# Masked attention with residual norm: full-width fp32 matmuls written as pairs of 64 columns, and one conversion a tile later

## The chip, the cores and the metric

One core of a Trainium2 chip. The time is the device time of one execution in microseconds (us). The core has TensorE (PE, matmuls; PEld is its weight loads), VectorE (DVE), ScalarE (ACT), GpSimd (POOL) and SyncE (SP, which here only issues DMAs). They run their own instruction queues in order and wait for each other through semaphores.

## The reference

Eight graphs of 1024 nodes with 256 features, each with its own random adjacency mask (a node is connected with a chance of 1 in 128). Four heads of 64, single precision throughout:

```
q, k, v = split_heads(x @ Wq), split_heads(x @ Wk), split_heads(x @ Wv)
sim  = einsum('bhid,bhjd->bhij', q, k) * 64 ** -0.5
sim  = where(adj[:, None], sim, -finfo.max)
attn = softmax(sim, axis=-1)
out  = einsum('bhij,bhjd->bhid', attn, v) -> (b, n, 256)
result = layernorm(x + out @ Wo + bo)        # over 256 features, eps 1e-5
```

## The kernel before

The work goes in 16 phases: eight batches b, and in each the pair of heads pp = 0 and pp = 1 (s = 2b + pp). Inside a phase, eight tiles j of 128 keys against all 1024 queries, as two halves f of 512. Per tile and half, PE forms the scores of both heads (line 299, three products of rounded high and low parts with 64 contraction rows each, two heads at once in the two halves of the array's rows) and adds minus the row's maximum (line 303). VectorE adds the transposed mask in PSUM (line 439). ACT takes the exponential (line 613) into one of four probability buffers. PE multiplies it with the values (line 315): for each head a stationary of 64 columns, the two heads side by side in the array's columns. POOL adds up the probabilities of the eight tiles (line 803); PE sums them over partitions at the start of the next phase (line 353, also pairs of 64 columns).

The maxima are found one phase ahead: per tile and half, PE forms the rounded scores the other way round (line 325), VectorE adds the mask and takes the maximum (line 460). At the end of a phase VectorE has 16 columns of maxima in two places of the tile m (128 x 80); PE transposes m with a transpose instruction (line 330) and VectorE and ACT place the rows in mrow (lines 474 and 628), which line 303 reads.

The rest is spread as extras over the tiles by an order that is written out by hand (`phase_order`), and which PE, VectorE and ACT all follow. A tile is: maxima, scores of half 0, scores of half 1, maxima, attention of the tile before, extras, and last a conversion. The extras of pp = 0 are values 3 (tile 1), four projections for the next batch (tiles 2 to 5), outputs 0 and 1 (tile 6) and 2 (tile 7); of pp = 1 projections in tiles 1, 2, 4 and 7 and values 0 and 1 in tiles 3 and 5, and the layer norm's scaling on ACT. The transposition of m and output 3 or values 2 open a phase. The first batch has no outputs, the last no projections or values.

A projection (`project`, line 335) is two fp32 matmuls of a full 128-column stationary with 512 moving columns into one bank; `values` (line 343) and `output` (line 363) are four with 256 moving columns, two into each half of a bank. Each fp32 matmul shows as two records of PE.

Six PSUM banks go round in a ring in the written order (`BankRing`): maxima and scores take two each, every extra one. So a projection's bank is free only when the exponential that read it six banks earlier is done.

The adjacency arrives as bytes, 256 rows at a time, and ACT turns it into 0 or minus 2^100 in bf16 (`convert`, line 602): four conversions for the plain and four for the transposed mask in each batch. The order has a conversion at the end of tiles 0, 2, 4 and 6; the one in tile 0 is the fourth of its kind. Three byte buffers go round; SP's load waits for the conversion three back, and SP issues all loads and stores in one order.

At the start of a phase ACT has, behind the exponentials of tile 0: two copies of the last phase's attention (line 676), two of the row sums (line 653), logarithm and exponential for the reciprocal (lines 617 and 619), and then the conversion of tile 0. POOL's order in a phase: two low parts for the next phase (line 767), the sum of tile 1, the small steps of the layer norm (lines 776 to 787, pp = 1 only), the normalisation of the last phase (lines 754 to 761), the sums of tiles 2 to 7, and in pp = 1 the bias for y (line 814).

Of the kernel before, what the change touches and what calls it, by code (L numbers as in the profile page):

```python
# [12 lines left out]

P = 128
HALF = 512
BIG = 2.0 ** 100
EPS = 1e-5

# [2 lines left out]


def phase_order(pp):

    begin = {0: [("v", 2)], 1: [("o", 3)]}[pp]
    extra = {
        0: {1: [("v", 3)], 2: [("prj", 0)], 3: [("prj", 1)], 4: [("prj", 2)], 5: [("prj", 3)], 6: [("o", 0), ("o", 1)], 7: [("o", 2)]},
        1: {1: [("prj", 0), ("agg", 0)], 2: [("prj", 1)], 3: [("v", 0), ("scale", 0)], 4: [("prj", 2), ("scale", 2)],  # L30
            5: [("v", 1), ("scale", 4)], 6: [("scale", 6)], 7: [("prj", 3)]},
    }[pp]
    after = {0: {7: [0, 1]}, 1: {0: [2, 3]}}[pp]
    order = [("mt", 0)] + begin
    for j in range(8):
        order += [("max", (j, 0)), ("s", (j, 0)), ("s", (j, 1)), ("max", (j, 1))]
        order += [("st", c) for c in after.get(j, [])]
        order += [("att", j - 1)] if j else [("att_before", 7), ("raw", 0), ("l", 0), ("l", 1)]
        order += extra.get(j, [])
        if j % 2 == 0:  # L40
            order.append(("conv", j))
    return order


ORDERS = [phase_order(0), phase_order(1)]


# [30 lines left out]
def masked_attention_residual_norm(nc, xt, x, adj, adjt, wq, wk, wv, wo, bo, out):  # L78
    B, N, D = x.shape
    H = 4  # L80
    DH = D // H
    PAIRS = H // 2
    T = N // P
    KT = D // P
    SCALE = DH ** -0.5
    RING = 4
    assert T == 8 and KT == 2 and DH == 64 and PAIRS == 2 and N == 2 * HALF

# [7 lines left out]
    with ExitStack() as ctx:  # L96
        def sb(name, shape, dt=F32):
            return ctx.enter_context(nc.sbuf_tensor(name, shape, dt))

        def psum(name, shape):  # L100
            return ctx.enter_context(nc.psum_tensor(name, shape, F32))

        def sem(name):
            return ctx.enter_context(nc.semaphore(name))

        w_sb = [sb(f"w{n}", [P, KT, D]) for n in ("q", "k", "v", "o")]
        bias_row = sb("bias_row", [P, D])
        ident = sb("ident", [P, P])
# [11 lines left out]
        xt_sb = sb("xt_sb", [P, KT, N])  # L120
# [12 lines left out]
        ot = sb("ot", [P, PAIRS, N])  # L133
# [1 line left out]
        rsum = sb("rsum", [P, N])  # L135
        y = sb("y", [P, T, D])
        mx = sb("mx", [P, T, 2, 2])
        m = sb("m", [P, DH + 2 * T])
        stats = sb("stats", [P, T, 6])
        mv = sb("mv", [P, T, 2])  # L140
        near = sb("near", [P, T])
# [4 lines left out]

        all_banks = [psum(f"ps{i}", [P, HALF]) for i in range(6)]
        ot_ps = psum("ot_ps", [P, 2, HALF])

# [4 lines left out]
        S = {n: sem(n) for n in names.split()}  # L154
# [5 lines left out]
        def n_unit(s, j, f, h):  # L160
            return s * 32 + (4 * j + 2 * f + h + 1)
# [4 lines left out]
        def n_max(s, i, f, h):  # L166
            return s * 32 + (4 * i + 2 * f + h + 1)
# [4 lines left out]
        def n_row(s):  # L172
            return s * 4 + 4
# [4 lines left out]
        def n_four(b, c):  # L178
            return b * 4 + (c + 1)

        def n_conv(b, c, transposed):
            return b * 8 + (4 * transposed + c + 1)
# [39 lines left out]
        def _(sp):  # L222
# [7 lines left out]
            def load_xt(b, f):  # L230

                if b > 0:
                    sp.wait_ge(S["prj_full"], n_prj(b * 2 - 1, 2 * f + 1))
                    sp.wait_ge(S["v_full"], n_four(b - 1, 2 * f + 1))
                fs = slice(f * HALF, (f + 1) * HALF)
                sp.dma_start(xt_sb[:, :, fs], xt_v[b][:, :, fs]).then_inc(xt_in[f], 16)
# [40 lines left out]
        def _(pe):  # L277
            ring = BankRing(all_banks)

            def take(kind, idx, b, pp):  # L280
                banks = []
                for bank, before in ring.take(kind, idx, b, pp):
                    if before is not None:
                        pe.wait_ge(*bank_free(*before))
                    banks.append(bank)
                return banks

            def scores(s, r, j, f, banks):
# [4 lines left out]
                if j == 0 and f == 1:  # L293
                    pe.wait_ge(S["mrow1_done"], n_row(s))
                js, fs = slice(j * P, (j + 1) * P), slice(f * HALF, (f + 1) * HALF)
                for keys, queries in ((hi[r][1], hi[r][0]), (hi[r][1], lo[r][0]), (lo[r][1], hi[r][0])):
# [8 lines left out]
            def attend(s, pp, j):  # L305
# [4 lines left out]
                for f in range(2):  # L310
                    pe.wait_ge(S["p_ready"], n_unit(s, j, f, 1))
                    fs = slice(f * HALF, (f + 1) * HALF)
                    for h in range(2):
# [13 lines left out]

            def rows(s, bank):
                pe.wait_ge(S["m_done"], s * 2 + 2)
                nc.tensor.transpose(bank[0:DH + 2 * T, 0:P], m[:], ident[:]).then_inc(S["mt_full"], 1)  # L330

            def project(pp, k, bank):
                which, f = k % 2, k // 2
                for kt in range(KT):
                    last = nc.tensor.matmul(bank[:], w_sb[which][:, kt, pp * P:(pp + 1) * P],  # L335
                                            xt_sb[:, kt, f * HALF:(f + 1) * HALF], start=(kt == 0), stop=(kt == KT - 1))
                last.then_inc(S["prj_full"], 1)

            def values(c, bank):
                for t in range(2):  # L340
                    j = 2 * c + t
                    for kt in range(KT):
                        last = nc.tensor.matmul(bank[:, t * D:(t + 1) * D], xt_sb[:, kt, j * P:(j + 1) * P],  # L343
                                                w_sb[2][:, kt, :], start=(kt == 0), stop=(kt == KT - 1))
                last.then_inc(S["v_full"], 1)

            def row_sums(s, f, bank, after):
# [11 lines left out]
            def output(c, bank):  # L359
                for t in range(2):  # L360
                    i = 2 * c + t
                    for kt in range(KT):
                        last = nc.tensor.matmul(bank[:, t * D:(t + 1) * D], ot[:, kt, i * P:(i + 1) * P],  # L363
                                                w_sb[3][:, kt, :], start=(kt == 0), stop=(kt == KT - 1))
                last.then_inc(S["o_full"], 1)

            def body(b, par, first, last):
# [58 lines left out]
            for c in range(4):  # L426
                bank, = take("o", c, B, 0)
# [162 lines left out]
        def _(act):  # L590
            ring = BankRing(all_banks)

            def convert(b, c, transposed):
                n = n_conv(b, c, transposed) - 1
                act.wait_ge(adj_in[n % 3], 16 * (n // 3 + 1))
                if b > 0:
                    if transposed:
                        act.wait_ge(S["masked"], n_unit(b * 2 - 1, 2 * c + 1, 1, 1))
                    else:
                        act.wait_ge(S["max_red"], n_max(b * 2 - 1, 2 * c + 1, 1, 1))  # L600
                dst = (mask_t if transposed else mask_n)[:, 2 * c:2 * c + 2, :]
                nc.scalar.activation(dst, adj_u8[n % 3][:], ACT.Copy, bias=-BIG, scale=BIG).then_inc(S["conv"], 1)  # L602

# [74 lines left out]
            def body(b, par, first, last):  # L678
                for pp in range(2):
                    s, r = b * 2 + pp, 2 * par + pp  # L680
                    for kind, idx in ORDERS[pp]:
                        if kind == "conv":
                            if idx == 0 and not (first if pp == 0 else last):
                                convert(b if pp == 0 else b + 1, 3, pp == 0)
                            elif idx == 0 and first and pp == 0:
                                convert(0, 3, True)
                            elif idx > 0 and not last:
                                convert(b + 1, idx // 2 - 1, pp == 1)
                            continue
                        if not present(kind, pp, first, last):  # L690
                            ring.skip(kind)
                            continue
                        banks = [bank for bank, _ in ring.take(kind, idx, b, pp)] if kind in BANKS_OF else []
                        if kind == "s":
                            exp(s, *idx, banks)
                        elif kind == "mt":
                            rows(s, banks[0])
                        elif kind == "prj":
                            high_part(s + 2, (r + 2) % 4, idx, banks[0])
                        elif kind == "v":  # L700
                            values(b + pp, idx, banks[0])
                        elif kind == "l":
                            row_sums(s - 1, idx, banks[0])
                        elif kind == "raw":
                            raw_step(s - 1, 1 - pp, b, first)
                        elif kind == "agg":
                            deviation(b - 1, slice(0, T), b)
                        elif kind == "scale":
                            scale(b - 1, slice(idx, idx + 2))
# [139 lines left out]
```

## Time and profile before

| | |
|---|---|
| median of 3 runs | 920.1 us (919.29 to 921.13) |
| profiled execution | 917.38 us, span 915.7 us |
| busy: PE, PEld | 861.1 us (94%), 452.9 us (49%) |
| busy: DVE, ACT, POOL | 734.3 us (80%), 600.3 us (66%), 742.9 us (81%) |
| granted TensorE clock, mean | 0.990 |
| DMA | 43.97 MB, 48 GB/s on average |

Busy is time with at least one instruction of the engine running, and matmuls overlap, so a PE that is busy 94% isn't at its peak. A busy share is a mean over stages with different limits. In a timeline a row is a run of equal instructions: start, time from the first start to the last end, engine, line, operation, tiles, shape and count, and in brackets the idle time of that engine ahead of it with what ended it. `128*128 128x512` is a full-width stationary with 512 moving columns, `128*64` one of 64 columns, `64*128` one with 64 contraction rows. The end of a matmul is modelled and lies after the start of the next, so the distance between starts is what a matmul costs.

### The profile page before, as it was taken

The numbers are of one execution on the slowest core, as the hardware profiler recorded it, in microseconds if no ns is written. First come the engines' busy times: TensorE is split into PE (matmuls) and PEld (weight loads), VectorE is DVE, ScalarE is ACT, GpSimd is POOL, SyncE is SP. The second block draws the span as 40 slices with busy tenths as digits, with TensorE's granted clock in tenths as the row PEclk, the third lists the DMA queues.
The fourth block names the chain that finished last, engine by engine and source line by source line (L and its number), as shares of the span: only waits on it lengthen the run. The fifth ranks groups of instructions, "written<-read, shape, count | busy, mean of one in ns | idle before, by whom it ended". The sixth has DMA issues, their size and how long they took to land.

```text
span 915.7 us, 13406 instructions
## 1 busy us (share of the span) xinstructions
PE 861.1 (94%) x4504; PEld 452.9 (49%) x4504; DVE 734.3 (80%) x1776; ACT 600.3 (66%) x970; POOL 742.9 (81%) x269
## 2 busy tenths in 40 slices
PE   6789999999999999999999999999999999999874
PEld 2444455454554545455554545545555455556333
DVE  2888787888878978789787888779887797788686
ACT  4666667647776567756786577765777656763651
POOL 2247799986999789996999969998699969999603
PEclk9899999999999999999999999999999999999998
DMA  4210021100230004100041001300032000200021
GB/s 155 81 47 24 12 67 50 37 22 24 74 100 24 13 24 138 47 24 12 13 140 46 24 12 59 127 24 13 24 108 66 24 23 15 90 1 1 1 93 46
DMA packets 39826, 43.97 MB, mean 48 GB/s; under 512 B 1744, under 2 KB 35664, under 8 KB 39760
## 3 DMA queue, kind: packets, MB, share of 16 engines
q1 hardware_dynamic: 39760, 43.13, 14.9%
q8 instruction: 37, 0.61, 0.3%
q14 instruction: 29, 0.24, 0.1%
HBM read 34.73 MB, written 8.39 MB: 47 GB/s over the span
## 4 chain that ended last, share of the span: by engine, by line
PE 59%; DVE 23%; ACT 7%; POOL 6%; issue 3%; DMA 1%; SPq 0%; ACTq 0%; DVEq 0%; POOLq 0%
PE ot_ps L315 15%; PE ps L335 12%; PE ps L299 11%; DVE ps L460 10%; DVE ps L439 7%; PE ps L325 7%; PE ps L343 6%; POOL psums L803 4%; PE ps L303 4%; ACT probs L613 4%; PE ps L363 3%; ACT mask_n L602 2%; DVE stats L490 2%; PE ps L353 2%; ACT mask_t L602 1%
## 5 line engine op out<-in xcount | busy, mean ns | idle before, releaser
L460 DVE CUSTOM_DVE_ANT_0 ps<-ps,mask_n 128x512 f32<-128x512 f32 x512 | 342.6, 714 | 141.3 <-PE ps L325 141.3
L803 POOL TENSOR_TENSOR psums<-psums,probs 128x2048 f32<-128x2048 f32 x90 | 410.7, 4563 | 30.3 <-ACT probs L613 20.8
L613 ACT ACTIVATE probs<-ps 128x512 f32<-128x512 f32 x512 | 279.7, 595 | 145.7 <-DVE ps L439 135.8
L439 DVE TENSOR_TENSOR ps<-ps,mask_t 128x512 f32<-128x512 f32 x512 | 322.5, 698 | 8.1 <-PE ps L303 8.1
L315 PE MATMUL ot_ps<-probs,v_sb 128*64 128x512 f32 x1024 | 248.5, 606 | 0.0
L299 PE MATMUL ps<-staged 64*128 64x512 f32 x1536 | 225.3, 396 | 10.0 <-ACT probs L613 8.5
L299 PEld LDWEIGHTS ps<-staged 64*128 64x128 f32 x1536 | 145.7, 185 | 48.6 <-ACT probs L613 17.2
L325 PE MATMUL ps<-staged 64*128 64x512 f32 x512 | 121.2, 467 | 7.1 <-ACT probs L613 3.2
L803 POOL TENSOR_TENSOR psums<-probs 128x2048 f32<-128x2048 f32 x15 | 68.8, 4584 | 72.0 <-ACT probs L613 72.0
L315 PEld LDWEIGHTS ot_ps<-probs,v_sb 128*64 128x64 f32 x1024 | 62.3, 136 | 107.7 <-issue 105.3
L325 PEld LDWEIGHTS ps<-staged 64*128 64x128 f32 x512 | 51.4, 183 | 109.2 <-issue 62.2
L303 PE MATMUL ps<-mrow,sel 64*128 64x512 f32 x512 | 103.3, 392 | 0.0
L767 POOL TENSOR_TENSOR staged<-plain,staged 128x1024 fp32r<-128x1024 f32 x32 | 75.2, 2372 | 19.9 <-ACT staged L641 19.9
L639 ACT COPY plain<-ps 128x512 f32<-128x512 f32 x64 | 37.5, 586 | 81.2 <-PE ps L335 77.5
L335 PE MATMUL ps<-xt_sb,wq 128*128 128x512 f32 x128 | 65.1, 632 | 11.1 <-DMA xt_sb<-in_xt_dram 5.8
L460 DVE DVE_READ_ACCUMULATOR2_ANT mx<- 128x1 f32 x512 | 72.4, 141 | 0.0
L343 PE MATMUL ps<-wv,xt_sb 128*128 128x256 f32 x256 | 64.7, 397 | 7.3 <-ACT probs L613 7.2
L602 ACT ACTIVATE mask_n<-adj_u 128x2048 bf16<-128x2048 uint8 x32 | 60.9, 1902 | 7.3 <-DMA adj_u<-in_adj_dram 7.3
L363 PE MATMUL ps<-wo,ot 128*128 128x256 f32 x256 | 61.7, 393 | 3.5 <-DVE ot L573 3.5
L335 PE MATMUL ps<-xt_sb,wk 128*128 128x512 f32 x128 | 63.7, 620 | 0.0
L343 PEld LDWEIGHTS ps<-wv,xt_sb 128*128 128x128 f32 x256 | 47.1, 194 | 32.3 <-ACT probs L613 26.0
L602 ACT ACTIVATE mask_t<-adj_u 128x2048 bf16<-128x2048 uint8 x32 | 60.7, 1899 | 0.0
(66 smaller groups left out, 654.5 us busy)
## 6 DMA issues: line engine op xcount, KB each, us to landing
xt_sb<-in_xt_dram SPq DMA_DIRECT2D x16, 512.0 KB, 3.7
adj_u<-in_adj_dram SPq DMA_DIRECT2D x32, 256.0 KB, 3.2
adj_u<-in_adjt_dram SPq DMA_DIRECT2D x32, 256.0 KB, 2.7
y<-in_x_dram SPq DMA_DIRECT2D x8, 1024.0 KB, 5.7
out_dram<-y SPq DMA_DIRECT2D x16, 512.0 KB, 2.9
wq<-in_wq_dram SPq DMA_DIRECT2D x1, 256.0 KB, 2.7
wk<-in_wk_dram SPq DMA_DIRECT2D x1, 256.0 KB, 4.5
wv<-in_wv_dram SPq DMA_DIRECT2D x1, 256.0 KB, 3.0
```

The source lines that it names most:

```text
L299: nc.tensor.matmul(banks[h][:], keys[own, js], queries[own, fs], start=keys is hi[r][1] and queries is hi[r][0], stop=False)
L303: nc.tensor.matmul(banks[h][:], sel[own], mrow[own, fs], start=False, stop=True).then_inc(S["st_full"], 1)
L315: last = nc.tensor.matmul(ot_ps[h * DH:(h + 1) * DH, f], v_sb[:, j, c:c + DH], probs[j % RING][:, h, fs], start=(j == 0), stop=(j == T - 1))
L325: nc.tensor.matmul(banks[h][:], hi[r][0][own, i * P:(i + 1) * P], hi[r][1][own, f * HALF:(f + 1) * HALF], start=True, stop=True).then_inc( ...
L335: last = nc.tensor.matmul(bank[:], w_sb[which][:, kt, pp * P:(pp + 1) * P], xt_sb[:, kt, f * HALF:(f + 1) * HALF], start=(kt == 0), stop=( ...
L343: last = nc.tensor.matmul(bank[:, t * D:(t + 1) * D], xt_sb[:, kt, j * P:(j + 1) * P], w_sb[2][:, kt, :], start=(kt == 0), stop=(kt == KT ...
L363: last = nc.tensor.matmul(bank[:, t * D:(t + 1) * D], ot[:, kt, i * P:(i + 1) * P], w_sb[3][:, kt, :], start=(kt == 0), stop=(kt == KT - 1))
L439: nc.vector.tensor_tensor(out=banks[h][:], in0=banks[h][:], in1=mask_t[:, j, f * HALF:(f + 1) * HALF], op=ALU.add).then_inc(S["masked"], 1)
L460: nc.vector.tensor_tensor_reduce(out=banks[h][:], in0=banks[h][:], in1=mask_n[:, i, f * HALF:(f + 1) * HALF], scale=1.0, scalar=-3.0e38, o ...
L602: nc.scalar.activation(dst, adj_u8[n % 3][:], ACT.Copy, bias=-BIG, scale=BIG).then_inc(S["conv"], 1)
L613: nc.scalar.activation(probs[j % RING][:, h, f * HALF:(f + 1) * HALF], banks[h][:], ACT.Exp, scale=SCALE).then_inc(S["p_ready"], 1)
L803: nc.gpsimd.tensor_tensor(out=psums[:], in0=(probs[0] if j == 1 else psums)[:], in1=probs[j % RING][:], op=ALU.add).then_inc(S["sum_done"], 1)
```

## The change

Projections, values, outputs and the transposition of m are each written as two matmuls with a 64-column half of the stationary, into partitions 0 to 63 and 64 to 127 of the same bank, with the same moving columns. The transposition becomes a plain matmul with the identity, and m grows from 80 to 128 columns. The conversion at the end of tile 0 moves to the end of tile 1; those of tiles 2, 4 and 6 stay.

```diff
+COLUMNS = (slice(0, 64), slice(64, 128))
@@ phase_order
-        if j % 2 == 0:
-            order.append(("conv", j))
+        if j in (1, 2, 4, 6):
+            order.append(("conv", j // 2))
@@
-        m = sb("m", [P, DH + 2 * T])
+        m = sb("m", [P, P])
@@ rows, on PE
-                nc.tensor.transpose(bank[0:DH + 2 * T, 0:P], m[:], ident[:]).then_inc(S["mt_full"], 1)
+                for half in COLUMNS:
+                    last = nc.tensor.matmul(bank[half, 0:P], m[:, half], ident[:], start=True, stop=True)
+                last.then_inc(S["mt_full"], 1)
@@ project
                 for kt in range(KT):
-                    last = nc.tensor.matmul(bank[:], w_sb[which][:, kt, pp * P:(pp + 1) * P],
-                                            xt_sb[:, kt, f * HALF:(f + 1) * HALF], start=(kt == 0), stop=(kt == KT - 1))
+                    for half in COLUMNS:
+                        last = nc.tensor.matmul(bank[half], w_sb[which][:, kt, pp * P + half.start:pp * P + half.stop],
+                                                xt_sb[:, kt, f * HALF:(f + 1) * HALF], start=(kt == 0), stop=(kt == KT - 1))
@@ values
-                        last = nc.tensor.matmul(bank[:, t * D:(t + 1) * D], xt_sb[:, kt, j * P:(j + 1) * P],
-                                                w_sb[2][:, kt, :], start=(kt == 0), stop=(kt == KT - 1))
+                        for half in COLUMNS:
+                            last = nc.tensor.matmul(bank[half, t * D:(t + 1) * D], xt_sb[:, kt, j * P + half.start:j * P + half.stop],
+                                                    w_sb[2][:, kt, :], start=(kt == 0), stop=(kt == KT - 1))
@@ output
-                        last = nc.tensor.matmul(bank[:, t * D:(t + 1) * D], ot[:, kt, i * P:(i + 1) * P],
-                                                w_sb[3][:, kt, :], start=(kt == 0), stop=(kt == KT - 1))
+                        for half in COLUMNS:
+                            last = nc.tensor.matmul(bank[half, t * D:(t + 1) * D], ot[:, kt, i * P + half.start:i * P + half.stop],
+                                                    w_sb[3][:, kt, :], start=(kt == 0), stop=(kt == KT - 1))
@@ body, on ACT
-                            if idx == 0 and not (first if pp == 0 else last):
-                                convert(b if pp == 0 else b + 1, 3, pp == 0)
-                            elif idx == 0 and first and pp == 0:
-                                convert(0, 3, True)
+                            if idx == 0 and not (last and pp == 1):
+                                convert(b + pp, 3, pp == 0)
                             elif idx > 0 and not last:
-                                convert(b + 1, idx // 2 - 1, pp == 1)
+                                convert(b + 1, idx - 1, pp == 1)
```

## Rows read from the trace of the kernel before

**Rows 1.** Page, part 4: shares of the chain that ended last, by engine.

```profile
PE 59%; DVE 23%; ACT 7%; POOL 6%; issue 3%; DMA 1%; SPq 0%; ACTq 0%; DVEq 0%; POOLq 0%
```

**Rows 2.** Windows of one batch: stretch, length; busy of PE, PEld, DVE, ACT, POOL; clock, DMA, GB/s.

```profile
322.90:366.90 44.00, 43.51 (x237) 23.00 (x236) 35.28 (x84) 31.78 (x56) 42.53 (x19) 1.00 0.26 79
366.90:409.50 42.60, 41.84 (x220) 21.53 (x218) 32.48 (x77) 29.91 (x44) 41.79 (x13) 1.00 0.11 33
409.50:431.00 21.50, 20.75 (x114) 11.20 (x113) 20.82 (x58) 13.53 (x23) 12.66 (x5) 1.00 0.07 22
```

**Rows 3.** Timeline of PE: the last pair of an attention, then the row sums.

```profile
422.04 0.60 PE L315 MATMUL ot_ps<-probs,v_sb 128*64 128x512 f32 x2
422.46 1.89 PE L353 MATMUL ps<-psums,ones 128*64 128x512 f32 x8
```

**Rows 4.** Timelines of PE and PEld: the last pair of an attention, then a projection.

```profile
398.85 0.60 PE L315 MATMUL ot_ps<-probs,v_sb 128*64 128x512 f32 x2
...
399.38 1.98 PE L335 MATMUL ps<-xt_sb,wk 128*128 128x512 f32 x4
...
399.38 0.30 PEld L335 LDWEIGHTS ps<-xt_sb,wk 128*128 128x128 f32 x2 [0.81 <-ACT probs L613]
399.92 0.19 PEld L335 LDWEIGHTS ps<-xt_sb,wk 128*128 128x128 f32 x1 [0.24 <-issue]
400.35 0.19 PEld L335 LDWEIGHTS ps<-xt_sb,wk 128*128 128x128 f32 x1 [0.24 <-issue]
```

**Rows 5.** Timeline of PE: the last pair of an attention, outputs 0 and 1, maxima.

```profile
405.26 0.60 PE L315 MATMUL ot_ps<-probs,v_sb 128*64 128x512 f32 x2
...
405.79 3.72 PE L363 MATMUL ps<-wo,ot 128*128 128x256 f32 x16
409.44 0.49 PE L325 MATMUL ps<-staged 64*128 64x512 f32 x2
```

**Rows 6.** Timeline of PE: the transposition of m and the output behind it.

```profile
415.82 0.27 PE L330 MATMUL ps<-ident,m 128*80 128x128 f32 x1
415.93 0.60 PE L363 MATMUL ps<-wo,ot 128*128 128x256 f32 x2
```

**Rows 7.** Timeline of ACT at the start of an odd phase.

```profile
420.66 2.31 ACT L613 ACTIVATE probs<-ps 128x512 f32<-128x512 f32 x4 [1.46 <-DVE ps L439]
...
427.07 1.89 ACT L602 ACTIVATE mask_n<-adj_u 128x2048 bf16<-128x2048 uint8 x1
428.88 2.04 ACT L613 ACTIVATE probs<-ps 128x512 f32<-128x512 f32 x4
```

**Rows 8.** Timeline of PE: row sums of an even phase; first group of tile 1, even and odd.

```profile
366.86 1.94 PE L353 MATMUL ps<-psums,ones 128*64 128x512 f32 x8
...
373.94 1.99 PE L343 MATMUL ps<-wv,xt_sb 128*128 128x256 f32 x8 [0.76 <-ACT probs L613]
...
429.50 1.98 PE L335 MATMUL ps<-xt_sb,wq 128*128 128x512 f32 x4 [0.75 <-ACT probs L613]
```

**Rows 9.** Timeline of DVE from even tile 7 to odd tile 1.

```profile
409.55 0.69 DVE L484 TENSOR_TENSOR y<-ps,y 128x512 f32<-128x512 f32 x1 [0.96 <-PE ps L363]
...
417.37 0.68 DVE L474 TENSOR_TENSOR mrow<-ps,place 80x512 fp32r<-80x512 f32 x1
...
419.82 2.52 DVE L439 TENSOR_TENSOR ps<-ps,mask_t 128x512 f32<-128x512 f32 x4
...
426.08 2.52 DVE L439 TENSOR_TENSOR ps<-ps,mask_t 128x512 f32<-128x512 f32 x4
```

**Rows 10.** Timeline of POOL: ends of stretch A, next odd phase, first idle time after 755.

```profile
322.91 4.58 POOL L803 TENSOR_TENSOR psums<-probs 128x2048 f32<-128x2048 f32 x1 [7.15 <-ACT probs L613]
...
366.67 4.58 POOL L814 TENSOR_TENSOR y<-y,bias_row 128x2048 f32<-128x2048 f32 x1
...
430.99 4.58 POOL L803 TENSOR_TENSOR psums<-probs 128x2048 f32<-128x2048 f32 x1 [7.13 <-ACT probs L613]
...
857.35 0.20 POOL L776 TENSOR_TENSOR newton_t<-near 128x8 f32<-128x8 f32 x1 [7.34 <-ACT near L662]
```

## The prediction

> **What bounds the kernel now.** I read the chain that ended last first: TensorE holds 59% of it, VectorE 23%, while GpSimd, busy four fifths of the span, has 6% [rows 1]. A share over the whole span can't say what a change in one stage is worth, so next came the windows of one batch, cut where the releaser changes. One phase is one batch and one pair of heads; I call a phase with pair 0 even and with pair 1 odd. A batch repeats every 108.08 us (322.91 to 430.99, the same POOL instruction in two batches [rows 10]), and its three stretches have different limits [rows 2]:
>
> - **Stretch A, 322.9 to 366.9** (odd phase, from tile 1 on): POOL is busy 42.53 of 44.00 us, PE 43.51. POOL begins the odd phase's sums at 322.91, as soon as ACT has written the probabilities of tile 1, goes through seven sums, the small deviation steps and a normalisation, and turns to the next job at 366.67 [rows 10]. The row sums on PE (line 353) start at 366.86, on its heels [rows 8]. So the stretch is 43.95 us of POOL, with PE as tight beside it.
> - **Stretch B, 366.9 to 409.5** (even phase, row sums to the second output chunk): PE is busy 41.84 of 42.60, VectorE 32.48. POOL has 41.79, but it runs up to two tiles behind and meets nobody who waits. PE sets it.
> - **Stretch C, 409.5 to 431.0** (even tile 7, odd tile 0 and the start of tile 1): VectorE 20.82 of 21.50. It waits 0.96 us for the output product ahead of 409.55 and then no more; its masks of odd tile 1 end at 426.08 + 2.52 = 428.60 [rows 9]. Behind them ACT decides: it runs an adjacency conversion (line 602) at 427.07 and only then, at 428.88, the four exponentials, which end at 430.92 and release POOL [rows 7, 10].
>
> **The change part by part.** *Drains.* PE's timeline shows what it costs to go from 64-column pairs to full-width matmuls. From the last pair of line 315 to the row sums, which are 64-column pairs too, is 422.04 to 422.46: 0.42. From the last pair to a full-width projection is 398.85 to 399.38, to an output product 405.26 to 405.79: 0.53 both [rows 3 to 5]. The first full-width matmul is late again, because its weights had to wait for the drain: the loads of the next ones stand at 399.92 and 400.35, so the first step is 0.54 and the next 0.43 [rows 4]. A group behind an attention pays 0.11 twice, by rounded rows; as pairs it would pay neither. I take **0.20 us a group**. What follows, the maxima, is row-tiled before and after, so the exit stays.
>
> *Rate.* The 0.20 holds only if a slot of two halves takes as long as one full-width pass. For 512 columns the rows say so: eight records of line 353, four slots, last 1.89, the last one 0.60 of it, so (1.89 − 0.60)/3 = 0.43 a slot [rows 3], against 0.43 a full-width pass. Pairs of 256 columns, which values and output products become, are nowhere in the trace. Today 16 records take 405.79 to 409.44 = 3.65; with the first load and the drain behind it taken off as 0.11 and 0.10, that is 0.215 each [rows 5]. Lower end for a slot: 0.215, half of 0.43, since the columns set it; upper end: 0.43, halves one after the other. A weight load and a matmul of 128 columns together took 0.11 (415.82 to 415.93 [rows 6]), so the four instructions of a slot can go out in 0.22. I take 0.215, because the nearest rows, the 64-column pairs of rows 3, overlap fully.
>
> *Maxima's transposition.* One record at 0.11 becomes two passes of two halves with 128 columns, each a quarter of 0.43: 0.21 in all, so +0.10, 16 times. In stretch C it is hidden: it starts at 415.82, and VectorE comes to its first reader (line 474) only at 417.37, busy with other work [rows 6, 9]. In the odd phase it counts against PE, beside POOL. The Trainium skill (Perfetto Trace Analysis, Transposes) wants transposes done as such and not as standard matmuls, since they skip arithmetic. By that rule all 16 would be paid, 1.7 us, and the sum below would be 23.1 in place of 24.8; the trace has no reader waiting for it in stretch C. The wider memset of m is done once, in the prologue.
>
> *Conversion.* The fourth conversion of each kind leaves tile 0, where it stands behind the row-sum copies and the reciprocal and ahead of tile 1's exponentials, for tile 1, behind the exponentials and the projection or values copy. Two things wait for it today. PE waits for a bank that the first exponential frees: 0.75 us ahead of 429.50 (odd) and 0.76 ahead of 373.94 (even) [rows 8]; both go, since the exponentials can start at 427.07. And POOL: with the masks done at 428.60 and the exponentials following as a tile earlier (masks 419.82 + 2.52 = 422.34, exponentials 420.66 + 2.31 = 422.97, 0.63 later [rows 7, 9]), they end at 429.23 and not at 430.92: **1.69 us** earlier. Queued behind the moved conversion are tile 2's exponentials. In the odd phase ACT has two projection copies, two small steps and the conversion ahead of them; I estimate them up to 0.9 us late, which still frees the bank about 0.3 us before the next projection asks. The conversion's readers come at tile 6. SP's load that waits for it, and what is behind that on SP's queue, starts one tile later, for a conversion five tiles on. Cost zero; if that cover were gone, up to one conversion of 1.89 a phase.
>
> **The sum.** Stretch B: the stall 0.76, plus six groups (values 3, four projections, outputs 0 and 1) at 0.20 = 1.2, makes 2.0. Stretch C: 1.69 by the earlier exponentials; its own groups lie beside VectorE. Stretch A: POOL's 43.95 stays. PE gains there 0.75 + 6 × 0.20, less 0.10 for the transposition and 0.10 as a margin for a values group that is held by ACT: 1.75, about what it needs to keep up with POOL's earlier start; more would be worth nothing. Late next is POOL in A, PE still in B, VectorE in C. A batch shrinks by 3.7 to 104.4 us.
>
> Over the run: phase 0 has five groups where PE is the limit, 1.0. C comes seven times with a conversion to move, 7 × 1.69 = 11.8; B counts six times, 6 × 2.0 = 12.0. The last even phase gives nothing: from 755 on, POOL's first idle time is the one ahead of 857.35 [rows 10], and behind it no projection or values remain. Together 24.8 off the profiled execution's 917.38 (span 915.7): 892.6. The median of the three timed runs is 2.7 above that execution, so I say **895.5**.
>
> **Rivals.**
> *1. Pairs of 256 columns run 15% slow* (0.248 a slot), by four instructions in so short a time. For it: no row shows them. Against: the 0.11 for two instructions [rows 6]. Eight slots a chunk × 0.033 = 0.26; three chunks in B cost 0.8, three in A take PE's gain to 0.97, which then binds instead of POOL: 1.0 + 7 × 0.97 + 6 × 1.2 = 15 off: 905.
> *2. Pairs give nothing, the conversion alone counts.* If the drain stays (the halves differ in something from line 315), B gains 0.76 and A is held by PE at 0.75: 7 × 0.75 + 6 × 0.76 = 9.8 off: 910. Its mirror, pairs good and the conversion's stall back at tile 2, leaves 1.0 + 6 × 1.2 = 8.2 off: 912.
> *3. Slower: the halves overlap only in part.* Both halves of a projection stream the same xt_sb columns, where each half of line 315 has its own. A slot longer by a share f costs 12.0 f in B (seven chunks of 1.72) and 10.3 f in A (six). It outweighs 2.0 and 1.75 from f = 0.17 on; at f = 1 it adds some 19 a batch, and the time is near 1050. For it: the missing row; against: rows 3. The Trainium skill (TensorE: Matmul & The Clock Gate, Measured speedup vs the span model) lists 2.38-fold for three column tiles; as an estimate from that page f = 3/2.38 − 1 = 0.26, which gives (3.1 − 2.0) + (2.7 − 1.75) = 2.1 more a batch, about 934. The trace disagrees: 0.43 in pairs and in full width is a speedup of two for two [rows 3, 4].
> *4. No change*, because another engine binds at once: against it, PE alone is short in B [rows 2].
>
> **Chances and range.** Forecast (891 to 901) 0.60; rival 1 with what lies between it and the forecast 0.15; rival 2 and its mirror 0.12; rival 3 0.09; rival 4 0.04. The range 888 to 911 holds the forecast, rival 1 and rival 2 without its mirror; 888 is reached if PE's margins and the rows' rounding all turn out well. About 0.2% (1.8 us) is what a measurement of this kernel can tell from no change. Faster 0.87, same 0.04, slower 0.09.
>
> **What would show it.** Right: from a last pair of line 315 to the first pair of a projection, values or output 0.43 in place of 0.53; values and output slots of 0.22; no wait of PE for line 613 ahead of tile 1's group; POOL's 43.95 us unchanged in A, its idle time ahead of the first odd sum shorter, and PE waiting for it at the row sums; batches of 104.4 us. Wrong: two halves that start more than a few hundredths of a us apart, slots of 0.25 or more, a new wait of PE for ACT at tile 2, or batches that stay at 106 or more.

## The result, and the profile after

896.06 us, median of 4 runs (894.19 to 897.4), against 919.92 us (919.29 to 921.13) for the kernel before, in four runs beside it: a ratio of 0.9738, 95% interval 0.9716 to 0.9759, 23.9 us less. The forecast was 895.5. The profiled execution took 896.73, its span 895.0 us.

The chain that ended last has moved onto TensorE, and VectorE's share has nearly halved [rows 1]:

```profile
PE 78%; DVE 13%; ACT 4%; POOL 3%; issue 1%; DMA 1%; SPq 0%; ACTq 0%; DVEq 0%; POOLq 0%
```

Line numbers have moved: attention 318, projection 341, values 350, output 371, transposition 334, row sums 360, POOL's sums 809, its bias 820, exponential 621, VectorE's residual 492. In PE's timeline of the changed kernel, a projection and two outputs behind an attention:

```profile
389.69 0.60 PE L318 MATMUL ot_ps<-probs,v_sb 128*64 128x512 f32 x2
390.12 1.89 PE L341 MATMUL ps<-xt_sb,wk 128*64 128x512 f32 x8
391.94 0.50 PE L328 MATMUL ps<-staged 64*128 64x512 f32 x2
...
396.33 3.62 PE L371 MATMUL ps<-wo,ot 128*64 128x256 f32 x32
399.88 0.50 PE L328 MATMUL ps<-staged 64*128 64x512 f32 x2
...
406.15 0.44 PE L334 MATMUL ps<-ident,m 128*64 128x128 f32 x4
406.39 1.93 PE L371 MATMUL ps<-wo,ot 128*64 128x256 f32 x16
```

The maxima behind the projection of [rows 4], in the kernel before:

```profile
401.30 0.50 PE L325 MATMUL ps<-staged 64*128 64x512 f32 x2
```

Read the starts, not the lengths. The step from the attention is 0.43 where it was 0.53 [rows 4]; the projection lasts 1.82 up to the maxima where it lasted 1.92 (399.38 to 401.30); 32 records of 256 columns, 16 slots of two halves, take 3.55 where 16 full-width records took 3.65 [rows 5]. With the prediction's 0.10 for the exit taken off, a slot costs (3.55 − 0.10)/16 = 0.215, as one full-width record did. The transposition takes 0.24 to the next start, 0.11 before [rows 6].

The start of an odd phase on ACT, then the two starts of tile 1's groups on PE, and the row sums ahead of them:

```profile
416.56 1.06 ACT L627 ACTIVATE rsum<-rsum 128x1024 f32<-128x1024 f32 x1
417.53 2.16 ACT L621 ACTIVATE probs<-ps 128x512 f32<-128x512 f32 x4
...
422.61 1.89 ACT L610 ACTIVATE mask_n<-adj_u 128x2048 bf16<-128x2048 uint8 x1
```

```profile
359.29 1.94 PE L360 MATMUL ps<-psums,ones 128*64 128x512 f32 x8
...
365.46 1.90 PE L350 MATMUL ps<-wv,xt_sb 128*64 128x256 f32 x16
...
419.03 1.46 PE L341 MATMUL ps<-xt_sb,wq 128*64 128x512 f32 x6
```

No conversion stands between the reciprocal and the exponentials [rows 7], and PE's waits of 0.75 us ahead of tile 1's groups [rows 8] are gone: neither row has a bracket. The ends of the three stretches, on POOL and on VectorE:

```profile
315.28 4.58 POOL L809 TENSOR_TENSOR psums<-probs 128x2048 f32<-128x2048 f32 x1 [5.11 <-ACT probs L621]
...
359.10 4.59 POOL L820 TENSOR_TENSOR y<-y,bias_row 128x2048 f32<-128x2048 f32 x1
...
419.76 4.58 POOL L809 TENSOR_TENSOR psums<-probs 128x2048 f32<-128x2048 f32 x1 [4.92 <-ACT probs L621]
...
836.89 0.20 POOL L782 TENSOR_TENSOR newton_t<-near 128x8 f32<-128x8 f32 x1 [8.78 <-ACT near L670]
```

```profile
400.00 0.69 DVE L492 TENSOR_TENSOR y<-ps,y 128x512 f32<-128x512 f32 x1 [0.96 <-PE ps L371]
```

Stretch A runs from POOL's first odd sum to the row sums on PE, B from there to the second residual on VectorE, C from there to POOL's next first odd sum. From these starts, for this batch (315.28, 359.29, 400.00, 419.76) and the one of before [rows 8 to 10]:

| us | A | B | C | batch |
|---|---|---|---|---|
| before | 43.95 | 42.69 | 21.44 | 108.1 |
| forecast | 43.95 | 40.7 | 19.75 | 104.4 |
| after | 44.01 | 40.71 | 19.76 | 104.5 |

The windows of the three stretches show the same [rows 2]: PE is now busy without a break in B and C, VectorE in C, POOL and PE all but in A.

```profile
315.20:359.30 44.10, 43.59 (x279) 22.03 (x276) 36.42 (x95) 33.20 (x58) 42.56 (x19) 1.00 0.26 84
359.30:400.00 40.70, 40.70 (x260) 20.27 (x260) 32.50 (x77) 30.08 (x44) 40.03 (x12) 1.00 0.11 34
400.00:419.80 19.80, 19.80 (x132) 10.56 (x134) 19.77 (x49) 11.86 (x22) 14.60 (x6) 1.00 0.04 13
```

### The profile page after: what moved, and what is told of

Read it like the earlier page. It is cut to its first block, busy times and chain, and to the rows that moved or that the text cites. A ratio compares the mean times of both kernels' runs of the same rounds, so it can differ in the third digit from the quotient of the medians.

```text
span 895.0 us, 15038 instructions
## 1 busy us (share of the span) xinstructions
PE 850.3 (95%) x5320; PEld 430.6 (48%) x5320; DVE 734.4 (82%) x1776; ACT 599.3 (67%) x970; POOL 744.1 (83%) x269
## 4 chain that ended last, share of the span: by engine, by line
PE 78%; DVE 13%; ACT 4%; POOL 3%; issue 1%; DMA 1%; SPq 0%; ACTq 0%; DVEq 0%; POOLq 0%
PE ot_ps L318 21%; PE ps L302 16%; PE ps L341 11%; PE ps L328 9%; PE ps L350 6%; PE ps L371 6%; DVE ps L468 5%; PE ps L306 5%; DVE ps L447 4%; PE ps L360 3%; ACT probs L621 3%; POOL psums L809 3%; DVE psums L456 1%; DMA adj_u<-in_adj_dram 1%; PE ps L334 1%
## 5 line engine op out<-in xcount | busy, mean ns | idle before, releaser
L341 PE MATMUL ps<-xt_sb,wq 128*64 128x512 f32 x256 | 62.3, 608 | 5.4 <-DMA xt_sb<-in_xt_dram 5.4
L350 PE MATMUL ps<-wv,xt_sb 128*64 128x256 f32 x512 | 63.0, 389 | 1.8 <-ACT probs L621 1.7
L371 PE MATMUL ps<-wo,ot 128*64 128x256 f32 x512 | 60.7, 386 | 3.4 <-DVE ot L581 3.4
L341 PE MATMUL ps<-xt_sb,wk 128*64 128x512 f32 x256 | 60.8, 595 | 0.1
L306 PEld LDWEIGHTS ps<-mrow,sel 64*128 64x128 f32 x512 | 50.3, 186 | 9.7
```

Of the source, the lines that this page charges most:

```text
L306: nc.tensor.matmul(banks[h][:], sel[own], mrow[own, fs], start=False, stop=True).then_inc(S["st_full"], 1)
L341: last = nc.tensor.matmul(bank[half], w_sb[which][:, kt, pp * P + half.start:pp * P + half.stop], xt_sb[:, kt, f * HALF:(f + 1) * HALF], s ...
L350: last = nc.tensor.matmul(bank[half, t * D:(t + 1) * D], xt_sb[:, kt, j * P + half.start:j * P + half.stop], w_sb[2][:, kt, :], start=(kt ...
L371: last = nc.tensor.matmul(bank[half, t * D:(t + 1) * D], ot[:, kt, i * P + half.start:i * P + half.stop], w_sb[3][:, kt, :], start=(kt == ...
```

## The experiments

In each profile I took the same three stretches, of the batch that begins between 310 and 330 us; from the third batch on they repeat within 0.1 us wherever A is near 44. Times are medians, with the ratio to the kernel before, which ran beside each group of them: 919.59 us for the first four, 918.78 for the next four, 920.18 for the last two.

| | time, us | ratio (95%) | A | B | C |
|---|---|---|---|---|---|
| conversion alone | 907.73 | 0.9865 (0.9841 to 0.9889) | 44.68 | 41.81 | 19.76 |
| pairs alone | 913.9 | 0.9935 (0.9912 to 0.9959) | 43.98 | 41.67 | 21.46 |
| values, outputs full width | 904.04 | 0.9827 (0.9801 to 0.9853) | 44.31 | 41.03 | 20.12 |
| transpose instruction | 898.18 | 0.9762 (0.9734 to 0.9789) | 44.02 | 40.69 | 19.79 |
| scaling later | 897.7 | 0.9761 (0.9737 to 0.9785) | 44.03 | 40.65 | 19.76 |
| steps on VectorE | 944.45 | 1.0277 (1.0251 to 1.0302) | 51.91 | 40.63 | 19.76 |
| steps and scaling | 946.45 | 1.0299 (1.0272 to 1.0327) | 51.73 | 40.64 | 19.79 |
| halves apart (2 runs) | 898.23 | 0.9774 (0.9726 to 0.9822) | 44.01 | 40.81 | 19.76 |
| no refinement | 891.51 | 0.9683 (0.9652 to 0.9714) | 43.86 | 40.62 | 19.75 |
| no refinement, scaling later | 889.24 | 0.9659 (0.9628 to 0.9691) | 43.39 | 40.67 | 19.78 |

**The two parts, each alone.** The kernel before with the conversion moved (its lines on ACT as in the change):

```diff
-        if j % 2 == 0:
-            order.append(("conv", j))
+        if j in (1, 2, 4, 6):
+            order.append(("conv", j // 2))
```

> The kernel before with the conversion moved and every matmul at full width. My theory (three stretches with different limits): the stretch C loses 1.7 us a batch, B its 0.76 us stall, but A is then held by PE, which gains only its 0.75 us stall there: a batch of 106.6 us, about 10 us off, 910. Rival (both parts simply add, the pairs are worth PE's own 93 groups x 0.20 = 18.6 us): the conversion is left with 24 - 18.6 = 5 off, 915.

The changed kernel with these lines, and those on ACT, the other way:

```diff
-        if j in (1, 2, 4, 6):
-            order.append(("conv", j // 2))
+        if j % 2 == 0:
+            order.append(("conv", j))
```

> The changed kernel with the conversion back in tile 0. My theory: A stays at POOL's 43.95 us and C at its 21.4, only B gains, 6 x 0.20 a batch, and phase 0 five groups: 8 us off, 912. Rival (PE is the bound everywhere and the parts add): 93 groups x 0.20 = 18 to 19 off, 901.

The conversion alone took 11.9 us off (919.59 to 907.73), the pairs alone 5.7. Together they take 23.9, more than the 17.6 of the sum, and the rows say where the rest is. With the conversion alone, POOL is done with the odd sums by 365.32, where its next job starts, and PE comes to the row sums 0.9 later; with the pairs alone PE is early and waits for POOL, and its wait for the first exponential of even tile 1 is still there. POOL and PE, conversion alone:

```profile
321.54 4.58 POOL L801 TENSOR_TENSOR psums<-probs 128x2048 f32<-128x2048 f32 x1 [5.46 <-ACT probs L613]
...
365.32 4.59 POOL L812 TENSOR_TENSOR y<-y,bias_row 128x2048 f32<-128x2048 f32 x1
```

```profile
366.22 1.89 PE L353 MATMUL ps<-psums,ones 128*64 128x512 f32 x8
```

POOL and PE, pairs alone (the bracket of the row sums names the exponential; POOL's sum ended just before, at 366.9):

```profile
323.14 4.58 POOL L811 TENSOR_TENSOR psums<-probs 128x2048 f32<-128x2048 f32 x1 [7.13 <-ACT probs L621]
...
366.92 4.60 POOL L822 TENSOR_TENSOR y<-y,bias_row 128x2048 f32<-128x2048 f32 x1
```

```profile
367.12 1.94 PE L360 MATMUL ps<-psums,ones 128*64 128x512 f32 x8 [0.61 <-ACT probs L621]
...
374.20 1.95 PE L350 MATMUL ps<-wv,xt_sb 128*64 128x256 f32 x16 [0.76 <-ACT probs L621]
```

So each part pays in A only with the other: the conversion makes POOL early, the pairs make PE early. The theory of three stretches is nearer than the adding-up of the rivals in both runs: 907.73 for its 910 against 915, and 913.9 for its 912 against 901. Its split of B was off: the stall was worth 0.9 (42.69 to 41.81) and not 0.76; the six groups were worth 1.0 beside the stall (42.69 to 41.67) and 1.1 without it (41.81 to 40.71), for 1.2. That the first group's drain lies under the stall would account for the step from 1.1 to 1.0; the rest was not followed up.

**Which pairs.** Values and outputs back at full width (outputs likewise):

```diff
-                        for half in COLUMNS:
-                            last = nc.tensor.matmul(bank[half, t * D:(t + 1) * D], xt_sb[:, kt, j * P + half.start:j * P + half.stop],
-                                                    w_sb[2][:, kt, :], start=(kt == 0), stop=(kt == KT - 1))
+                        last = nc.tensor.matmul(bank[:, t * D:(t + 1) * D], xt_sb[:, kt, j * P:(j + 1) * P],
+                                                w_sb[2][:, kt, :], start=(kt == 0), stop=(kt == KT - 1))
```

> The changed kernel with values and outputs at full width again; projections and the transposition stay pairs. My theory: each values or output group behind an attention pays its 0.20 us again, and the one behind the paired transposition pays it anew: B +0.4, A held by PE at about +0.5, C +0.1: some +0.9 a batch, 901 to 902. Rival (pairs of 256 columns bring nothing by themselves, the gain comes from the projections): 896, no change.

A, B and C together grew by 0.98 a batch against the changed kernel (0.9 expected), split 0.30, 0.32 and 0.36 where I had 0.5, 0.4 and 0.1: in C, PE has no room left either (busy 19.80 of 19.80 us above), so drains count there too. The time, 904.04, is 2 us above what I gave. The pairs of 256 columns earn their part.

**The transposition.**

```diff
-                for half in COLUMNS:
-                    last = nc.tensor.matmul(bank[half, 0:P], m[:, half], ident[:], start=True, stop=True)
-                last.then_inc(S["mt_full"], 1)
+                nc.tensor.transpose(bank[:, 0:P], m[:], ident[:]).then_inc(S["mt_full"], 1)
```

> The changed kernel with the transposition of m as one transpose instruction of 128 columns between paired groups. My theory: it saves the second pass and pays two drains, and 9 of 16 stand beside VectorE: within 1 us of the changed kernel, 895 to 897. Rival (a standard matmul for a transposition costs what it takes longer, 0.17 us each on the path): 893.

The stretches are the same to 0.03 us, so the way it is written is worth nothing in them, in either direction. The time, 898.18, is 1.2 above the range that I gave; its interval overlaps that of the changed kernel (0.9716 to 0.9759).

**What ends A.** Three ways to make one of its two holders shorter. The scaling on ACT one tile later, which takes a PE wait away:

```diff
-            1: {..., 4: [("prj", 2), ("scale", 2)],
-                5: [("v", 1), ("scale", 4)], ...},
+            1: {..., 4: [("prj", 2)],
+                5: [("v", 1), ("scale", 2), ("scale", 4)], ...},
```

> The changed kernel with the second pair of layer norm scalings on ACT moved from odd tile 4 to odd tile 5, which takes away PE's 0.5 us wait for ACT there. My theory (A is held by POOL, with PE 0 to 0.2 us behind): no change, at most 1 us faster. Rival (A is PE's): 0.5 a batch, 3 to 3.5 us faster, 893.

The layer norm's small steps on VectorE in place of POOL (all seven likewise):

```diff
+            def deviation(b):
+                ...
+                nc.vector.tensor_tensor(out=newton_t[:], in0=newton_t[:], in1=var[:], op=ALU.mult).then_inc(S["y_rstd"], 1)
+                ...
@@ body, on VectorE
+                        elif kind == "prj" and pp == 1 and idx == 1 and not first:
+                            deviation(b - 1)
@@ body, on POOL
-                            if pp == 1 and not first:
-                                deviation(b - 1)
```

> The changed kernel with the seven small layer norm steps moved from POOL to VectorE in odd tile 2 (the last batch's stay). POOL's share of A gets 1.9 us shorter. My theory (POOL and PE end A within 0.2 us of each other): 0.1 to 0.3 a batch, 1 to 2 us faster. Rival (POOL alone holds A): 1.9 a batch, 11 to 13 us faster, 884.

Both edits together:

> Both moves together. My theory (co-bound: neither is worth much alone, both together free the smaller of the two): 0.6 a batch, 3 to 5 us faster, 892. Rival (POOL alone): 884. Rival (A is bound elsewhere): no change.

The scaling alone changed nothing, as expected. The other two were built on a wrong price: A went to 52 us. The timelines of VectorE and POOL at the place:

```profile
333.89 0.16 DVE L511 TENSOR_SCALAR var<-mv 128x8 f32<-128x8 f32 x1
334.09 1.86 DVE L513 TENSOR_TENSOR newton_t<-newton_t,var 128x8 f32<-128x8 f32 x1
335.98 0.17 DVE L515 TENSOR_SCALAR newton_t<-newton_t 128x8 f32<-128x8 f32 x1
336.18 2.20 DVE L517 TENSOR_TENSOR rstd<-newton_t,near 128x8 f32<-128x8 f32 x1
338.42 0.17 DVE L519 TENSOR_TENSOR shift<-mv,rstd 128x8 f32<-128x8 f32 x1
338.62 2.20 DVE L521 TENSOR_SCALAR shift<-shift 128x8 f32<-128x8 f32 x1
```

```profile
334.03 1.90 POOL L782 TENSOR_TENSOR sums<-two,sums 128x1024 f32<-128x1024 f32 x1
336.00 2.36 POOL L784 TENSOR_TENSOR rsum<-rsum,sums 128x1024 f32<-128x1024 f32 x1
338.44 2.35 POOL L787 TENSOR_TENSOR ot<-ot,rsum 128x1024 f32<-128x1024 f32 x1
```

Operations on eight columns take under 0.2 or about 2. Each long one began 0.06 to 0.18 after a POOL operation and ended with it (334.09 + 1.86 = 335.95 and 334.03 + 1.90 = 335.93); each short one began ahead of POOL's next (335.98 and 336.00, 338.42 and 338.44). So where VectorE came second, it waited for POOL's operation to end. The Trainium skill (SBUF — State Buffer, Who interferes with whom) says that a VectorE instruction with two SBUF inputs contends with a GpSimd instruction that reads SBUF, that one in a two-port mode contends with GpSimd too, and that there the one that comes second blocks; this trace agrees, 0.17 against 1.86 to 2.20. Whether line 521, which has one input, ran in such a mode is not shown. Behind VectorE PE stood still, and then ran at the lower clock level. Its timeline, and the windows ahead and in:

```profile
342.27 0.80 PE L328 MATMUL ps<-staged 64*128 64x512 f32 x2 [5.60 <-DVE mx L468]
343.00 3.68 PE L318 MATMUL ot_ps<-probs,v_sb 128*64 128x512 f32 x8
```

```profile
315.00:340.00 25.00, 21.67 (x132) 10.54 (x128) 24.21 (x58) 18.05 (x30) 19.30 (x8) 1.00 0.08 22
340.00:347.00 7.00, 4.73 (x14) 1.68 (x16) 5.81 (x13) 2.30 (x4) 6.86 (x3) 0.51 0.00 0
```

The granted clock is 0.51 after the 5.6 us of standing still, and an attention takes 3.68 in place of 1.94. So these two say nothing on what ends A. The next pair takes work away from POOL without giving it to anyone (the first edit, and the scaling's edit on top of it):

```diff
-                nc.gpsimd.tensor_tensor(out=l, in0=l, in1=r, op=ALU.mult).then_inc(S["newton"], 1)
-                ...
-                nc.gpsimd.tensor_tensor(out=l, in0=two[:, 0:1].to_broadcast([P, width]), in1=l, op=ALU.subtract).then_inc(S["newton"], 1)
-                ...
-                nc.gpsimd.tensor_tensor(out=r, in0=r, in1=l, op=ALU.mult).then_inc(S["newton"], 1)
```

> The changed kernel without the three operations on POOL that refine the softmax's reciprocal (lines 760 to 764 of the changed kernel), so its output is less exact; POOL's share of A is 6.6 us shorter, and no other engine gets anything to do. My theory (PE ends A within 0.3 us of POOL): A goes from 44.0 to 43.7 to 43.9, 1 to 2 us off in all, 895. Rival (POOL alone holds A): A falls by more than 2 us, to below 42, and the time by 12 or more, to 884 or less.

> The same, and the second pair of scalings on ACT in odd tile 5 in place of 4. My theory (then nothing but PE holds A, and its 0.5 us wait for ACT there is gone): A 43.2 to 43.4, 0.7 a batch, 4 to 5 us off, 892. Rival (PE's wait there is hidden by something else): A as in the run before, 895.

POOL is now done 2.9 us ahead of PE, and A is still 43.86. POOL and PE without the refinement:

```profile
314.46 4.58 POOL L799 TENSOR_TENSOR psums<-probs 128x2048 f32<-128x2048 f32 x1 [5.43 <-ACT probs L621]
...
355.44 4.57 POOL L810 TENSOR_TENSOR y<-y,bias_row 128x2048 f32<-128x2048 f32 x1
```

```profile
358.32 1.89 PE L360 MATMUL ps<-psums,ones 128*64 128x512 f32 x8
```

With the scaling later as well A falls to 43.39, while the scaling alone had left it at 44.03. From POOL's next job to the row sums is 0.19 before (366.67 to 366.86 [rows 8, 10]), 0.20 with the pairs alone and 0.19 in the changed kernel, but 0.90 with the conversion alone and 2.88 here. So in the changed kernel POOL ends A, and PE could end it only 0.15 us earlier; only both together give more. Both times came out about 3 us below what I gave (891.51 and 889.24, for 895 and 892). Part of that is the run's last part: from POOL's last first odd sum to the end took 157.96 and 157.45 us, against 161.76 in the changed kernel and 160.50 with the halves apart. That is the last even phase, which POOL holds and in which I had counted no gain. No exact version among these beats the changed kernel.

**The halves apart.**

```diff
-                for kt in range(KT):
-                    for half in COLUMNS:
+                for half in COLUMNS:
+                    for kt in range(KT):
                         last = nc.tensor.matmul(bank[half], w_sb[which][:, kt, pp * P + half.start:pp * P + half.stop],
```

> The changed kernel with the two loops of a projection exchanged: first both passes of the one half over the contraction, then both of the other, so that the halves are no longer neighbours. My theory (matmuls start in the order in which they are written, and only neighbours in different columns overlap): 1.3 us more for each of 56 projections on the path, about 77 us slower, 970. Rival (each column half works off its own row of matmuls, whatever the order): no change, 896.

My theory fell, by some 70 us, far more than the spread of the two executions (894.6 and 901.87). A projection still takes 1.87 up to the maxima:

```profile
313.08 1.94 PE L341 MATMUL ps<-xt_sb,wq 128*64 128x512 f32 x8
314.95 0.50 PE L328 MATMUL ps<-staged 64*128 64x512 f32 x2
```

Four slots, not eight, so matmuls that were written one half after the other overlapped all the same. The weight loads differ: one goes out ahead of this group and three at its first start, where the changed kernel has two and two. The halves apart, then the changed kernel:

```profile
312.65 0.14 PEld L341 LDWEIGHTS ps<-xt_sb,wq 128*64 128x64 f32 x1 [0.28 <-ACT probs L621]
313.08 0.19 PEld L341 LDWEIGHTS ps<-xt_sb,wq 128*64 128x64 f32 x3 [0.29 <-issue]
```

```profile
389.69 0.14 PEld L341 LDWEIGHTS ps<-xt_sb,wk 128*64 128x64 f32 x2 [0.29 <-ACT probs L621]
```

So PE does not seem to have been given the order of the changed kernel. That each column half works off its own matmuls fits the total, but it is argued: the trace doesn't say which half a record belongs to, and whether PE got the order as written was not looked at.

## Why the prediction was right

- **Drains, 0.20 a group:** right in the rows. 0.43 for 0.53 at the entry and 1.82 for 1.92 a projection; values and outputs at full width again cost 0.98 a batch, for 0.9.
- **Rate of 256-column pairs, 0.215:** right, 3.55 for 32 records; rivals 1 and 3 fall with it.
- **Conversion, 1.69 earlier in C:** right. C is 19.75 to 19.79 in every kernel with the moved conversion, but for the one with values and outputs at full width, where it is 20.12; without the moved conversion it is 21.44 to 21.46.
- **Stall and groups in B, 2.0:** right as a sum (42.69 to 40.71), by shares of 0.9 and 1.0 in place of 0.76 and 1.2.
- **A stays at POOL's 43.95, PE's 1.75 just keeping up:** right, and the closest call: 44.01, with PE's own limit at 43.86. The prediction had PE 0.06 ahead (1.75 for 1.69).
- **ACT late at odd tile 2, the bank still free 0.3 ahead:** right. The exponentials begin straight behind the conversion, and the projection behind them has no wait:

```profile
424.41 2.04 ACT L621 ACTIVATE probs<-ps 128x512 f32<-128x512 f32 x4
```

```profile
425.24 1.89 PE L341 MATMUL ps<-xt_sb,wk 128*64 128x512 f32 x8
```

- **Transposition +0.10, hidden:** a little more, +0.13 (0.24 for 0.11 to the next start), and hidden in C as said: C came out at 19.76 for 19.75.
- **Phase 0 and the first C, 2.7 together:** not seen in the profiled execution. POOL's first odd sum began at 106.49, and at 106.43 before. The step that failed is the tacit one that the start runs at the same clock; that the clock took all of the 2.7 fits the profiles, but no edit shows it. The windows 44 to 50 and 50 to 54 us of the kernel before, of the changed one, and of the one with the halves apart:

```profile
44.00:50.00 6.00, 3.27 (x26) 2.25 (x24) 5.59 (x13) 3.69 (x6) 0.00 (x0) 0.98 0.00 0
50.00:54.00 4.00, 4.00 (x27) 2.24 (x24) 4.00 (x11) 3.02 (x5) 0.00 (x0) 1.00 0.20 66
```

```profile
44.00:50.00 6.00, 3.26 (x26) 2.26 (x24) 5.91 (x15) 2.42 (x5) 0.00 (x0) 1.00 0.00 0
50.00:54.00 4.00, 4.00 (x20) 2.48 (x18) 3.60 (x7) 2.25 (x4) 0.00 (x0) 0.57 0.02 4
```

```profile
44.00:50.00 6.00, 3.46 (x24) 2.34 (x24) 5.37 (x13) 2.74 (x5) 0.00 (x0) 0.92 0.00 0
50.00:54.00 4.00, 4.00 (x28) 2.36 (x30) 4.00 (x9) 2.19 (x4) 0.00 (x0) 1.00 0.00 0
```

PE is busy about half of the first window in all three, and only the middle one, the changed kernel, has the lower level in the second (0.57). With the halves apart the first odd sum began at 104.33, 2.1 earlier than before. The lower level stands again near 95 and 829 us in the changed kernel's profile (the latter shows in the 8.78 us ahead of 836.89, 7.34 before [rows 10]). So the profiled span fell by 20.7 us only. Ahead of the first of POOL's first odd sums nothing was gained. From there to the last it was 22.0 (106.43 to 755.23 before, 106.49 to 733.25 after), for 22.1 in the sum. Behind the last, where the sum had nothing, 1.3 was lost (161.8 us for 160.4).
- **The median, 895.5:** met by 896.06, in part by luck. The sum started from the profiled execution, and there 892.6 was forecast and 896.73 measured. The 2.7 between that execution and the median was added to the forecast; the changed kernel's profiled execution was 0.7 above its median.

The executions differ in the clock among themselves: 23 of the kernel before had a mean granted clock of 0.983 to 0.990 (mean 0.987) and 916.1 to 922.1 us, four of the changed one 0.984 to 0.988 (mean 0.9855). At the same 0.988 one of the changed kernel took 894.19 and two of the kernel before 919.6 and 919.8, which is 25.5 apart, for 24.8 in the sum. Whether pairs make the lower level more likely stays open: from 50 to 54 us it stood in eight of the ten profiles with pairs and in neither of the two without; each of the twelve has it earlier too, between 36 and 50 us.

## What to carry to other kernels

Cut a periodic kernel at the points where the releaser changes and give each stretch its own holder: both parts of this change were worth more together than apart (23.9 against 17.6), and the stretches said so beforehand. Where the array alternates between full-width and split matmuls, writing the few full-width ones as halves cost nothing in rate here (0.215 a slot both ways, with 256 columns) and saved about 0.2 us a group. A short operation that one engine puts ahead of another's release can be worth moving even if every engine's total stays the same: the conversion alone brought 11.9 us.

## What the hardware showed that I had not expected

- Matmuls of the two column halves overlapped even when they were written one half after the other: 1.87 us a projection for 1.82.
- VectorE operations of eight columns on SBUF took 0.17 us when they began ahead of POOL's next operation and 1.86 to 2.20 when they began behind it, three such in the phase shown; the masks, with one operand in PSUM, kept their mean of 0.70 in every profile, with POOL busy most of the time.
- After PE had stood still for 5.6 us the granted clock from 340 to 347 us was 0.51, the lower of its two levels. After 3.3 to 3.5 us of work in 6 it fell in one of the three profiles shown and not in the others.
